# Routing the last batch's tokens to experts in two groups, with the expert weights loaded in three lots

## The edit

The last batch becomes two routing groups: tiles 12 to 14, and tile 15. Measuring, normalizing, turning, choosing, counting, placing and scattering take a group instead of a batch. The first group's work stands inside the last attention steps and the drain behind them, in two banks of PSUM that the attention logits no longer use; the second group's stands behind the last addition. The scatter of batch 2 is cut into two halves. The W13 loads start at three points. Cut to its core:

```diff
+        W13_AFTER_LOGITS, W13_AFTER_SCANS, W13_AFTER_SUMS = [1], [6, 7], [2, 3, 4, 5]
+        GROUPS = [range(b * T, (b + 1) * T) for b in range(B - 1)] + [range(NT - T, NT - 1), range(NT - 1, NT)]
+        ROUTED = len(GROUPS) - 2
-        CHOOSE_AT, PLACE_AT, SCATTER_AT = [2, 8, 13], [4, 10, 16], [6, 11, 19]
+        CHOOSE_AT, PLACE_AT, SCATTER_AT = [2, 8, 13], [4, 10, 16], [6, 11]
+        def route_bank(gr):
+            return ps_x if gr < ROUTED else ps_l[2 + gr - ROUTED]
...
 # sync
-                sp.wait_ge(out_ps, NT)
-                for e in range(1, MOE_E):
+                for e in W13_AFTER_LOGITS + W13_AFTER_SCANS + W13_AFTER_SUMS:
+                    if e == W13_AFTER_LOGITS[0]:
+                        sp.wait_ge(logits, 2 * STEPS)
+                    if e == W13_AFTER_SCANS[0]:
+                        sp.wait_ge(prods, 4 * STEPS)
+                    if e == W13_AFTER_SUMS[0]:
+                        sp.wait_ge(pv, STEPS)
+                        sp.wait_ge(oT_done, NT)
                     sp.dma_start(W13[:, e], w13[e].rearrange("(c p) n -> p c n", p=P)).then_inc(loaded_w, 16)
...
 # gpsimd
-                    if s >= S and p == OUT_AT - QUADS:
+                    if S <= s < STEPS and p == OUT_AT - QUADS:
                         normalize(b - 1)
+                    if s == STEPS:
+                        normalize(ROUTED)
+                        scatter(ROUTED - 1, GROUPS[ROUTED - 1][0:2])
                     for rb, at in enumerate(SCATTER_AT):
                         if s == (B - 1) * S + at:
-                            scatter(rb)
-                scatter(B - 1)
+                            scatter(rb, GROUPS[rb])
+                scatter(ROUTED - 1, GROUPS[ROUTED - 1][2:T])
+                normalize(ROUTED + 1)
+                scatter(ROUTED, GROUPS[ROUTED])
+                scatter(ROUTED + 1, GROUPS[ROUTED + 1])
...
 # vector
                         add(late // S, late % S // QUADS)
-                    if s >= S and p == OUT_AT - QUADS:
+                    if s == out_step(B - 1, T - 2):
+                        measure(ROUTED)
+                        normalize(ROUTED)
+                    if s == STEPS + 1:
+                        choose(ROUTED)
+                        place(ROUTED)
+                    if S <= s < STEPS and p == OUT_AT - QUADS:
                         measure(b - 1)
...
-                last = B - 1
-                dve.wait_ge(rstd_done, B)
-                for t in range(T):
-                    dve.tensor_scalar(xn_all[:, last * T + t, :], batch(last, t), moments[:, t, 0:1],
-                                      rstd[:, t:t + 1], ALU.subtract, ALU.mult).then_inc(xn_done, 1)
+                last = ROUTED + 1
+                measure(last)
+                normalize(last)
                 choose(last)
                 place(last)
                 tables()
...
 # scalar
-                for n in range(C):
-                    copy_r(B - 1, n)
-                act.wait_ge(route, (B - 1) * R_ALL + R_GAP)
+                for gr in (ROUTED, ROUTED + 1):
+                    for n in range(C):
+                        copy_r(gr, n)
+                act.wait_ge(route, (ROUTED + 1) * R_ALL + 1)
...
 # tensor
                     turn(s - 1, 3)
-                last = B - 1
-                pe.wait_ge(kept, 2 * STEPS)
+                    if s == STEPS:
+                        pe.wait_ge(kept, 2 * STEPS)
+                        for n in range(C):
+                            turn_r(ROUTED, n, ps_l[n])
+                    if s == STEPS + 1:
+                        router_logits(ROUTED)
+                        count(ROUTED)
+                last = ROUTED + 1
+                pe.wait_ge(piece_done, B * NP + C * last)
                 for n in range(C):
                     turn_r(last, n, ps_l[n])
-                pe.wait_ge(h_done, NT)
                 router_logits(last)
                 count(last)
```

More of the change, by code:

```diff
@@ L369, in stick_breaking @@
         levels, ones, below = own("levels", [P, MOE_REGION]), own("ones", [P, P]), own("below", [P, P])
-        going_on, begin, start = own("going_on", [P, MOE_E, T]), own("begin", [P, MOE_E]), own("start", [P, MOE_E])
+        begin, start = own("begin", [P, MOE_E]), own("start", [P, MOE_E])
+        going_on = {n: own(f"going_on{n}", [P, MOE_E, n]) for n in (T, T - 1, 1)}
         best, best_at = own("best", [P, T, MOE_E]), own("best_at", [P, T, MOE_E], U32)
         best_f, gap = own("best_f", [P, T, MOE_E]), own("gap", [P, NT])
-        chosen = [own(f"chosen{k}", [P, MOE_E, T]) for k in range(2)]
-        either, total, upto = (own(x, [P, MOE_E, T]) for x in ("either", "total", "upto"))
-        slot_e, slot_f = own("slot_e", [P, MOE_E, T]), own("slot_f", [P, 2, T])
+        chosen_all = [own(f"chosen{k}", [P, MOE_E * T]) for k in range(2)]
+        either_all, total_all, upto_all = (own(x, [P, MOE_E * T]) for x in ("either", "total", "upto"))
+        slot_e_all, slot_f = own("slot_e", [P, MOE_E * T]), own("slot_f", [P, 2, T])
         counts, level_on = own("counts", [1, MOE_E]), own("level_on", [1, MOE_E, MOE_REGION])
@@ L386, in stick_breaking @@
         shares, tabled, cleared = sem("moe_shares"), sem("moe_tabled"), sem("moe_cleared")
[L387 to L390, removed]
+        picked = sem("moe_picked")
+        R_FLOAT = 2
         R_CHOSEN = R_FLOAT + 2
@@ L416, in stick_breaking, with by_expert, tiles_before @@
         OUT_AT = 7
+        W13_AFTER_LOGITS, W13_AFTER_SCANS, W13_AFTER_SUMS = [1], [6, 7], [2, 3, 4, 5]
+        GROUPS = [range(b * T, (b + 1) * T) for b in range(B - 1)] + [range(NT - T, NT - 1), range(NT - 1, NT)]
+        ROUTED = len(GROUPS) - 2
         TURN_AT = [(0, 1), (5, 6), (9, 12)]
         LOGITS_AT, COUNT_AT = [2, 8, 13], [4, 10, 16]
-        CHOOSE_AT, PLACE_AT, SCATTER_AT = [2, 8, 13], [4, 10, 16], [6, 11, 19]
+        CHOOSE_AT, PLACE_AT, SCATTER_AT = [2, 8, 13], [4, 10, 16], [6, 11]
+        def by_expert(flat, n):
+            return flat[:, 0:MOE_E * n].rearrange("p (e t) -> p e t", e=MOE_E)
+        def route_bank(gr):
+            return ps_x if gr < ROUTED else ps_l[2 + gr - ROUTED]
+        def tiles_before(gr):
+            return GROUPS[gr][0]
         def piece_no(b, name):
@@ L466, in _, with scatter @@
             def _(pool):
-                def scatter(b):
+                def scatter(gr, tiles):
                     pool.wait_ge(cleared, 32)
-                    pool.wait_ge(xn_done, (b + 1) * T)
-                    pool.wait_ge(route, b * R_ALL + R_SLOT)
-                    for t in range(b * T, (b + 1) * T):
+                    pool.wait_ge(xn_done, GROUPS[gr][-1] + 1)
+                    pool.wait_ge(route, gr * R_ALL + R_SLOT)
+                    for t in tiles:
                         for k in range(2):
@@ L493, in _ @@
                 pool.memset(below[:], 1.0).then_inc(consts, 1)
-                pool.memset(going_on[:, :, :], 1.0).then_inc(consts, 1)
-                pool.wait_ge(consts, 4)
+                for n in going_on:
+                    pool.memset(going_on[n][:, :, :], 1.0).then_inc(consts, 1)
+                pool.wait_ge(consts, 6)
                 pool.tensor_copy(numbers[:], numbers_i[:]).then_inc(consts, 1)
@@ L498, in _ @@
                                    pattern=[[1, P]], channel_multiplier=-1).then_inc(consts, 1)
-                pool.memset(going_on[:, :, 0:1], 0.0).then_inc(consts, 1)
+                for n in going_on:
+                    pool.memset(going_on[n][:, :, 0:1], 0.0).then_inc(consts, 1)
                 def slope(b):
@@ L515, in weigh_v, with normalize @@
                                        ALU.mult).then_inc(oT_done, 1)
[L517 to L521, removed]
-                        for t in range(T):
-                            pool.tensor_scalar(xn_all[:, b * T + t, :], batch(b, t), moments[:, t, 0:1],
+                def normalize(gr):
+                    mine = slice(GROUPS[gr][0] % T, GROUPS[gr][-1] % T + 1)
+                    pool.wait_ge(moments_done, 2 * (GROUPS[gr][-1] + 1) + gr + 1)
+                    pool.tensor_tensor(rstd[:, mine], var_eps[:, mine], half[:, mine], ALU.pow).then_inc(rstd_done, 1)
+                    if gr < ROUTED:
+                        pool.wait_ge(rstd_done, gr + 1)
+                        for n in GROUPS[gr]:
+                            t = n % T
+                            pool.tensor_scalar(xn_all[:, n, :], h[:, n, :], moments[:, t, 0:1],
                                                rstd[:, t:t + 1], ALU.subtract, ALU.mult).then_inc(xn_done, 1)
@@ L539, in _, with choose @@
-                scatter(B - 1)
+                            scatter(rb, GROUPS[rb])
[3 more added lines that the diff above has]
+                scatter(ROUTED + 1, GROUPS[ROUTED + 1])
             @block.vector
             def _(dve):
[L543 to L551, removed]
+                def choose(gr):
+                    base, n, first = gr * R_ALL, len(GROUPS[gr]), tiles_before(gr)
```

(104 more changed lines are left out.)

15 lines of the change are left out of this document (4 added, 11 removed).

## The program it belongs to

```python
h = h + _L0_attn_ref(_layernorm(h), Wq, Wk, Wv, Wo)
h = h + _L0_ffn_ref(_layernorm(h), moe_router, moe_w13, moe_w2)

def _moe_forward(x, moe_router, moe_w13, moe_w2):
    router_logits = jnp.einsum('td,de->te', x_flat, moe_router)
    topk_logits, topk_idx = jax.lax.top_k(router_logits, TOP_K)
    topk_weights = jax.nn.softmax(topk_logits, axis=-1)
    expert_ids = topk_idx.reshape(tokens * TOP_K)
    sort_idx = jnp.argsort(expert_ids, axis=0)
    x_sort = x_flat[token_ids[sort_idx]]
    w13_out = jax.lax.ragged_dot(x_sort, moe_w13, group_sizes)
    gate, up = jnp.split(w13_out, [MOE_DIM], axis=-1)
    out_dispatch = jax.lax.ragged_dot(jax.nn.silu(gate) * up, moe_w2, group_sizes)
    ...
```

## Where the time went without the edit

| What | us |
|---|---|
| Median of 3 runs | 1678.05 (1677.59 to 1681.43) |
| Profiled execution, its own time | 1681.38 |
| Profiled execution, span of the core | 1679.4 |
| TensorE busy in the span | 1518.1 (90%) |
| VectorE / ScalarE / GpSimd busy | 945.3 / 842.5 / 441.9 |

### Its profile

How to read it: one execution, slowest core, us unless ns; L and a number is a source line. 1 busy time by engine, 2 the same in 40 slices (tenths; PEclk the granted TensorE clock), 3 DMA queues, 4 the chain that set the end, 5 groups by cost and what they waited for, 6 DMA issues and landing times.

```text
span 1679.4 us, 27060 instructions
## 1 busy us (share of the span) xinstructions
PE 1518.1 (90%) x9146; PEld 958.0 (57%) x9146; DVE 945.3 (56%) x2599; ACT 842.5 (50%) x2040; POOL 441.9 (26%) x316
## 2 busy tenths in 40 slices
PE   3799999982999994799998988999999999999988
PEld 2456666662566663456665655565656565655654
DVE  2468888882111121566567587575656665757541
ACT  1378778650222221366665654646564646464632
POOL 4201231434001002500001344242433334343200
PEclk9899999985999997899999999999999999999998
DMA  5599000406111121250000000000000000000000
GB/s 104 180 348 319 2 1 1 149 30 231 48 45 45 49 90 44 72 184 14 9 5 14 23 32 4 4 4 4 4 2 4 16 4 17 4 29 4 29 13 19
DMA packets 73594, 92.40 MB, mean 55 GB/s; under 512 B 6351, under 2 KB 64789, under 8 KB 73461
## 3 DMA queue, kind: packets, MB, share of 16 engines
q1 hardware_dynamic: 67748, 75.07, 13.4%
q0 software_dynamic: 5712, 15.61, 3.3%
HBM read 39.68 MB, written 48.89 MB: 53 GB/s over the span
## 4 chain that ended last, share of the span: by engine, by line
PE 43%; DVE 9%; issue 4%; ACT 3%; POOL 1%; DMA 0%; ACTq 0%; DVEq 0%; POOLq 0%
PE pair L2002 9%; PE pair L1970 6%; PE pair L1886 5%; PE pair L1917 5%; PE pair L1897 4%; PE pair L1985 3%; PE pair L1937 3%; PE pair L2010 3%; DVE local_prob L1506 2%; DVE xn L1564 2%; ACT local_prob L1680 2%; PE pair L1979 1%; PE pair L1943 1%; DVE sb_w L1523 1%; DVE local_prob L1485 1%
## 5 line engine op out<-in xcount | busy, mean ns | idle before, releaser
L635 DVE TENSOR_TENSOR_SCAN sb_prod<-big,scan_floor 128x128 f32<-128x128 f32 (+3 forms) x256 | 208.5, 879 | 39.6 <-ACT big L711 23.3
L1689 ACT ACTIVATE local_probT<-pair 128x512 f32<-128x512 f32 x192 | 111.4, 593 | 208.7 <-PE pair L1897 207.7
L1680 ACT ACTIVATE local_prob<-local_prob,local_neg_max 128x256 f32<-128x256 f32 (+3 forms) x384 | 190.2, 500 | 22.5 <-DVE local_neg_max L1485 22.1
L1393 POOL TENSOR_TENSOR local_rnorm<-local_norm_sq,half 128x16 f32<-128x16 f32 x32 | 93.2, 2912 | 383.5 <-DVE local_norm_sq L1537 383.5
L2002 PE MATMUL pair<-local_probT,big 128*128 128x512 f32 (+1 forms) x352 | 162.1, 612 | 3.2 <-ACT local_probT L1767 3.2
L1069 PE MATMUL pair<-big,moe_x_inT 128*128 x312 | 149.0, 601 | 0.6 <-ACT moe_x_inT L1034 0.6
L1897 PEld LDWEIGHTS pair<-ident,local_prob 128*128 128x128 f32 x768 | 86.3, 142 | 69.9 <-issue 53.9
L1897 PE MATMUL pair<-ident,local_prob 128*128 128x128 f32 x768 | 118.4, 281 | 4.4 <-DVE local_prob L1501 2.5
L1506 DVE TENSOR_TENSOR local_prob<-local_prob,local_inv 128x512 f32<-128x512 f32 (+1 forms) x128 | 118.9, 929 | 4.4
L1014 DVE TENSOR_TENSOR moe_hidden<-pair,moe_act_gate 128x512 f32<-128x512 f32 x39 | 27.0, 692 | 161.7 <-PE pair L1069 161.7
L2002 PEld LDWEIGHTS pair<-local_probT,big 128*128 128x128 f32 (+1 forms) x352 | 65.9, 194 | 87.8 <-issue 74.2
(11 more groups left out here) (235 smaller groups left out, 2799.9 us busy)
## 6 DMA issues: line engine op xcount, KB each, us to landing
moe_in<-sb_zero SPq DMA_DIRECT2D x1, 17280.0 KB, 54.3
moe_out<-sb_zero SPq DMA_DIRECT2D x1, 17280.0 KB, 104.1
big<-w SPq DMA_DIRECT2D x8, 1024.0 KB
moe_x_in<-moe_in SPq DMA_DIRECT2D x39, 128.0 KB, 2.0
moe_out<-moe_y_out POOLq DMA_DIRECT2D x39, 128.0 KB, 2.0
big<-w SPq DMA_DIRECT2D x8, 512.0 KB
big<-wqkv SPq DMA_DIRECT2D x2, 1536.0 KB, 7.4
big<-w SPq DMA_DIRECT2D x4, 640.0 KB
```

What stands on the lines that cost most here:

```text
L635: dve.tensor_tensor_scan(prod[s % 2][:, qd, 0:w][:, ::-1], keep[s % 2][:, qd, 0:w][:, ::-1], scan_floor[:, N - w:N][:, ::-1], 0.0, ALU.mul ...
L1680: last = act.activation(own, own, ACT.Exp, bias=neg_max[:, a % 2, hd:hd + 1], scale=-1.0, accum_out=sums[:, a % 2, hd:hd + 1])
L1689: act.activation(probT[:, k, :], RING[SLOT["t", no] % 3], ACT.Copy).then_inc(turned_sb, 1)
```

## Measured

The edit saved 0.79% of the run time.

| What | before | after |
|---|---|---|
| Median, runs beside each other | 1680.6 (1677.59 to 1681.55, 8 runs) | 1666.15 (1665.08 to 1673.65, 8 runs) |
| Ratio, with 95% interval | | 0.9921 (0.9907 to 0.9936) |
| Profiled execution, its own time | 1681.38 | 1666.27 |
| Span of the core | 1679.4 | 1664.5 |
| Granted clock over the span | 0.962 | 0.967 |

The ratio is a gain of 13.3 us, between 10.8 and 15.6. It was forecast at 10.6, to 1667.5 us. Executions of one kernel differ: seven of the eight after lie between 1665.08 and 1666.88 us, at a granted clock of 0.967 to 0.970, and one took 1673.65 us at 0.963.

The account below looks back on a forecast made before the run. Nothing bound by throughput: a chain of short steps, 31.0 us from last addition to first expert load. Last addition 4.3 us later (390.2), scatters to 402.3, plus 4.0: load at 406.3, 10.6 us earlier, so 1667.5 us, range 1662.5 to 1673.

Parts of the forecast that it names:

- The number: First expert load at 406.3 us, 10.6 us earlier, a gain that reaches the end: 1667.5 us; faster by over 0.3% 0.88.
- The tail: Behind the last addition (390.2): one tile's placement at 399.2, last scatters to 402.3, plus 4.0 the first load at 406.3.
- The weights: Loads before the expert stage: the weights' last lot, 4 of 8 experts, lands by about 396 and is not last.
- the delay of the last addition: Group's transposes, logits (2.7 us), choice and count (2.9) ahead of the last projection, which waited 2.2 anyway: 4.3 us later, 390.2.
- The way to a slower kernel: Low clock lasts five tiles further into the expert stage, 3.8 us each: about 1686 us; chance of slower 0.03.

## Review

### Why the prediction was right, and what in it was off

The time came within the range, and the mechanism was the forecast one; one term of its sum was mis-sized, and the gain was larger than forecast. The main cause of the gain, as measured: three of the last batch's four tiles go through routing while the last attention steps drain, so that only one tile's routing and eight back-to-back scatters are left behind the last addition to h. From that addition to the first expert load went 31.0 us before and 16.0 after; the last addition itself comes 2.6 us later. The way from the last but one tile's addition to the first expert matmul is 12.4 us shorter, in two profiled executions that differ by 14.9; the measured gain is 13.3 (10.8 to 15.6).

- **The number.** The forecast gain of 10.6 us lies just under the measured interval. The time came nearer, 1667.5 against 1666.15, because the forecast counted from a median of three runs, 1678.05, where eight gave 1680.6: that part is luck.
- **The tail.** Forecast: reciprocal root of tile 15 done at 392.1, its placement at 399.2, last scatter issued at 402.3, first load at 406.3. Measured: 392.0, 398.6, 402.3 and 406.4. That the clock times agree so closely is luck in part: the last but one tile was added 1.9 us later than before, ahead of the changed work, and the delay behind it was 1.7 us shorter than forecast. From the end of the last addition to the first load, forecast 16.1 us and measured 16.0, it is not. The mechanism is the forecast one: GpSimd issues the last eight scatters without a gap, and the placement is ready first. With the batch cut into two and two tiles the tail took 20.6 us and GpSimd waited 4.6 us for the placement, so it is the number of tiles behind the last addition that counts.
- **The weights.** Forecast: the last lot lands by about 396 and is not last. It was not last, but the transfers, issued at about 385.4 when GpSimd's last product was done, ran on to about 401. The three lots of weights alone, without the split of the routing, gave nothing (ratio 0.9999, 0.9989 to 1.0009), as the scatters ended last before. With the routing split and the weights left in one lot the experts started 6.0 us later, when the weights had landed, and the gain fell to 0.3% (ratio 0.997). So the routing makes the gain, and the lots keep the weights from taking 6.0 of its 12.4 us back. The forecast said only that they would not be last, and not that the old loading would have been.
- **The mis-sized term: the delay of the last addition.** Forecast 4.3 us, as the first group's transposes, logits (2.7 us), choice and count (2.9 us) ahead of the last projection, less 2.2 us of waiting that it had anyway. Measured 2.6 us, and made up otherwise. TensorE's clock was taken as low throughout, as it was before (granted 0.54 and 0.50 of full speed, the 1.2 GHz level, between 370 and 390 us). In the kernel after it was 0.66 and 0.83 in these stretches, at full speed from 380 to 385 us, and twelve logits took 1.50 us. The added work is not shown to be the reason: with the lots alone, where the routing stands as before, the clock was 0.66 and 0.80 there, and the last addition came 1.0 us sooner behind the last but one than in the kernel before. Against that kernel the delay is 3.6 us. On the other side the forecast left out GpSimd's order: four scatters of batch 2 stand ahead of the last product, and with the group's routing moved behind the last projection this still started 1.84 us later than before, of 2.88 us with the change. Choice and count took 4.3 us from the end of the logits to the projection, because the second of two small VectorE operations was held up by that product (last section). That goes with the other 1.0 us: in the kernel with the weights in one lot choice was done before the product, and the projection started as late as with the routing behind it, 13.14 us behind the last but one addition.
- **Was the delay a price worth paying?** Yes: with logits, choice, count and placement moved behind the last projection, the last addition came 1.2 us sooner and the first expert matmul 4.8 us later; the kernel took 1674.8 us, against 1666.2.
- **The way to a slower kernel.** The low clock did not last longer in the expert stage: four expert matmuls took 3.70 us at its start, and it was back at full speed within 4.3 us of the start of the first one, before within 5.8; the stage was 0.8 us shorter than before.
- **What no step foresaw.** The profiled execution gains another 3.7 us between the next attention and the end, where nothing was changed, and lost 1.9 us ahead of the changed work. Both come with other dips of the clock. The 1.9 us are there with the lots alone too. The late part took 1001.1 to 1001.7 us in four profiled executions, with the same four dips in each, and 997.5 and 997.9 us in two with three. Pauses of about 6 and 12 us behind the experts did not show what decides them: two executions that entered that part at 672.8 and 673.0 us took 997.9 and 1001.4 us. They differ between runs of one kernel as well: one of the eight after took 1673.65 us at a granted clock of 0.963, the others at most 1666.88 at 0.967 or more. Three variants (the weights in one lot, the first group's routing behind the last projection, two and two tiles), whose way from the last but one addition to the experts was 4.2 to 6.0 us longer than the change's, were 8.7 to 9.5 us slower by their medians, beside runs of the kernel before that agree within 0.3 us (1680.4 and 1680.6). So 3 to 5 us of the distance to them are not explained by what they changed there. Their late part was 4.0 to 4.3 us longer in the profiled executions, which is of that size; what decides the dips stays open.

### What to carry to other kernels

Where a stage ends in a chain of small steps over several tiles, take all tiles but the last through the chain while the stage drains; what is left is the last tile's chain, or the serial issue of its transfers, whichever is longer, and both can be read from the rows before. Ask then which wait ends next: here the weights had landed about 10 us before they were needed, and with the tail 15 us shorter and their loading left alone they ended last. Work that is moved ahead is also put into queues that run in order, so look for what stands behind it there: here a product on GpSimd behind four scatters delayed the last projection by 1.8 us, and the routing ahead of it on TensorE by about 1.0 at most.

### What the runs showed of the hardware

A VectorE operation that reads two tiles in SBUF stood still while GpSimd ran a product. The two comparisons of the first group spanned 2.03 us in the kernel after, 1.93 of it in the second, and ended with GpSimd's product of 128x512 (384.05 to 385.33). Where no product ran beside them, with the weights in one lot, they took 0.28 us; there the product held up a scan of the placement (1.80 us, in the kernel after 0.21). With two and two tiles the comparisons met the product again:

```profile
381.93 1.92 DVE L587 TENSOR_TENSOR moe_chosen<-moe_numbers,moe_best_f 128x16 f32<-128x16 f32 x2
382.45 1.27 POOL L532 TENSOR_TENSOR sb_oT<-sb_summed,big 128x512 f32<-128x512 f32 x1
```

The Trainium skill, page "SBUF — State Buffer", section "Who interferes with whom", says that a VectorE instruction with two SBUF inputs contends with a GpSimd instruction that reads SBUF, and that the one that issues first holds the port for its whole length. These rows agree that the two contend, with about 1.7 us lost each time. Which issued first they do not settle: the second comparison's record starts 0.60 us before that of the product (383.45 against 384.05), and yet it is the one that waits.

The scatters were issued at the same 1.26 us each beside the weights' stream as without it, but the load that waits for all of them came later: 7.1 us behind the end of the last issue while weights streamed at about 410 GB/s (one lot), and 4.0 us where their stream had ended before.
